# Order of ScalarE's copies and a split GpSimd row difference in the second convolution stage of a spectral and spatial attention kernel

### What is the reference?

```python
def qkv(w1x1, b1x1, w3, w5):
    t = _conv(x, w1x1, b1x1)
    return jnp.concatenate([_conv(t, w3, pad=1, groups=groups), _conv(t, w5, pad=2, groups=groups)], axis=1)
...
attn_s = jax.nn.softmax(jnp.einsum('bhcn,bhdn->bhcd', q_s, k_s) * temp_s[None], axis=-1)
out_s = jnp.einsum('bhcd,bhdn->bhcn', attn_s, v_s).reshape(b, c, h, w)
out_s_l = jnp.concatenate([_conv(x, c3_w, pad=1, groups=groups), _conv(x, c5_w, pad=2, groups=groups)], axis=1)
ssa = _conv(jnp.concatenate([out_s, out_s_l], axis=1), projs_w)
return fsa + ssa
...
x = x + _L0_conv_ref(_gn(x), ...)
x = x + _L1_conv_ref(_gn(x), ...)
```

### Which lines change?

In a block, ScalarE's third copy (`out_minus(j, 2)`) stands ahead of `points_high`, whose wait for TensorE's previous block is dropped. In the second convolution stage alone, GpSimd makes the first six rows of the row difference when the `form` before has ended, and the last four with an instruction of its own, which from the second block on waits until VectorE has made the unit's rows (`vf`). The first stage's row difference stays one instruction; the counts that `form` waits for follow.

```diff
-        s_sp = count("s_row_steps", 2 * NJ - 1)
+        s_sp = count("s_row_steps", 3 * NJ - 2)
...
                     if not is_last(j):
-                        form(vf, at0, j + 1, s_pf, s_lf, j + 1, n_steps=j + NJ + 1)
+                        form(vf, at0, j + 1, s_pf, s_lf, j + 1, n_steps=2 * j + NJ + 2)
...
                     out_minus(j, 0)
                     out_minus(j, 1)
+                    out_minus(j, 2)
                     if not is_last(j):
-                        act.wait_ge(s_ob.sem, s_ob.at(b, j * 4))
                         points_high(s_pf, s_hf, j + 1, 1 - par)
-                    out_minus(j, 2)
...
-                def steps(j):
-                    xrows = lambda r0, n_: xpad[:, bass.ds(j * 8 + r0, n_), :].rearrange("p r w -> p (r w)")
-                    nc.gpsimd.tensor_tensor(usual.steps[:, 0:10 * WP], xrows(2, 10), xrows(0, 10), ALU.subtract).then_inc(s_sp.sem, 1)
+                def steps(j, r0=0, n_rows=10):
+                    xrows = lambda r_, n_: xpad[:, bass.ds(j * 8 + r_, n_), :].rearrange("p r w -> p (r w)")
+                    nc.gpsimd.tensor_tensor(usual.steps[:, r0 * WP:(r0 + n_rows) * WP], xrows(r0 + 2, n_rows), xrows(r0, n_rows), ALU.subtract).then_inc(s_sp.sem, 1)
...
+                pool.wait_ge(s_pq.sem, s_pq.at(b, NJ))
+                steps(0)
+                pool.wait_ge(s_pf.sem, s_pf.at(b, 1))
+                steps(1, 0, 6)
+                steps(1, 6, 4)
+                with pool.Fori(2, NJ) as j:
+                    pool.wait_ge(s_pf.sem, s_pf.at(b, j))
+                    steps(j, 0, 6)
+                    pool.wait_ge(vf.sem, vf.at(b, j * OUT_STEP - OUT_STEP + FORM))
+                    steps(j, 6, 4)
```

More of the change, by code:

```diff
@@ L1982, in image @@
             def image(b):
-                def steps(j):
-                    xrows = lambda r0, n_: xpad[:, bass.ds(j * 8 + r0, n_), :].rearrange("p r w -> p (r w)")
-                    nc.gpsimd.tensor_tensor(usual.steps[:, 0:10 * WP], xrows(2, 10), xrows(0, 10), ALU.subtract).then_inc(s_sp.sem, 1)
+                def steps(j, r0=0, n_rows=10):
+                    xrows = lambda r_, n_: xpad[:, bass.ds(j * 8 + r_, n_), :].rearrange("p r w -> p (r w)")
+                    nc.gpsimd.tensor_tensor(usual.steps[:, r0 * WP:(r0 + n_rows) * WP], xrows(r0 + 2, n_rows), xrows(r0, n_rows), ALU.subtract).then_inc(s_sp.sem, 1)
                 pool.wait_ge(s_of.sem, s_of.at(b, NK))
[L1989 to L2000, removed]
+                pool.wait_ge(s_pq.sem, s_pq.at(b, 1))
+                steps(1)
+                with pool.Fori(2, NJ) as j:
+                    pool.wait_ge(s_pq.sem, s_pq.at(b, j))
+                    steps(j)
+                pool.wait_ge(s_pq.sem, s_pq.at(b, NJ))
[3 more added lines that the diff above has]
+                steps(1, 6, 4)
+                with pool.Fori(2, NJ) as j:
+                    pool.wait_ge(s_pf.sem, s_pf.at(b, j))
+                    steps(j, 0, 6)
+                    pool.wait_ge(vf.sem, vf.at(b, j * OUT_STEP - OUT_STEP + FORM))
+                    steps(j, 6, 4)
             with pool.Fori(0, B) as b:
```

### Where does the old version spend its time?

How to read it: one execution, slowest core, us unless ns; L and a number is a source line. 1 busy time by engine, 2 the same in 40 slices (tenths; PEclk the granted TensorE clock), 3 DMA queues, 4 the chain that set the end, 5 groups by cost and what they waited for, 6 DMA issues and landing times.

```text
span 22967.4 us, 318013 instructions
## 1 busy us (share of the span) xinstructions
PE 20376.4 (89%) x97601; PEld 11618.6 (51%) x97601; DVE 19709.6 (86%) x25881; ACT 13584.2 (59%) x20743; POOL 13074.6 (57%) x4861
## 2 busy tenths in 40 slices
PE   4989998999999999888888888888888888888888
PEld 3777777777777777533333333333333333333333
DVE  4767676767676767899999999999999999999999
ACT  2434343434343434477777777777777777777776
POOL 0000000000000000499999999999999999999998
PEclk7999999999999999999999999999999999999999
DMA  3131414141414131444444444444444444444444
GB/s 98 64 117 63 119 61 120 61 121 60 122 59 123 57 117 48 157 167 167 193 167 167 192 168 167 193 167 167 194 167 167 194 167 167 193 167 167 189 167 165
DMA packets 1136131, 3206.91 MB, mean 140 GB/s; under 512 B 345769, under 2 KB 617530, under 8 KB 850106
## 3 DMA queue, kind: packets, MB, share of 16 engines
q1 hardware_dynamic: 1135546, 3199.60, 37.8%
HBM read 2900.83 MB, written 298.46 MB: 139 GB/s over the span
## 4 chain that ended last, share of the span: by engine, by line
PE 36%; DVE 9%; issue 7%; ACT 4%; DMA 2%; DVEq 0%; ACTq 0%; SPq 0%; POOL 0%; POOLq 0%
PE yp L2303 18%; PE pj L2259 9%; DVE hid L2526 5%; DVE hid L2532 3%; PE pj L2288 2%; PE pj L2318 2%; PE pj L2276 2%; PE pj L2267 2%; PE yp L2295 2%; ACT t L2385 1%; DVE delta L2568 1%; DMA bc<-bc_rows 1%; ACT xn L2399 1%; ACT du L2433 1%; ACT du L2441 1%
## 5 line engine op out<-in xcount | busy, mean ns | idle before, releaser
L2634 POOL TENSOR_TENSOR hid<-hid,bc 128x2048 f32<-128x2048 f32 x2048 | 7809.2, 3813 | 924.5 <-DVE carry L2540 921.6
L2303 PE MATMUL yp<-hid,ident 128*128 128x512 f32 x16384 | 7353.9, 598 | 435.9 <-POOL hid L2634 435.9
L1986 POOL TENSOR_TENSOR work<-xpad 128x1320 f32 (+1 forms) x248 | 740.5, 2986 | 8658.6 <-DVE work L1028 4927.8
L2303 PEld LDWEIGHTS yp<-hid,ident 128*128 128x128 f32 x16384 | 3042.8, 189 | 4640.7 <-issue 3962.0
L2526 DVE TENSOR_TENSOR_SCAN hid<-da,carry,t 128x512 f32<-128x512 f32 x3968 | 4858.0, 1266 | 110.9 <-DVE carry L2540 7.6
L2532 DVE TENSOR_TENSOR_SCAN hid<-t,carry,hid 128x512 f32<-128x512 f32 x3968 | 4829.0, 1259 | 31.2 <-ACT t L2374 29.9
L2627 POOL TENSOR_TENSOR hid<-bc,du 128x1024 f32<-128x1024 f32 x2048 | 4094.2, 1999 | 195.5 <-PE yp L2303 169.4
L1748 ACT ACTIVATE work<-bk 128x256 f32<-128x256 f32 (+2 forms) x3696 | 1624.0, 482 | 4348.2 <-PE bk L1367 4105.0
L2374 ACT ACTIVATE t<-delta,v_a 128x512 f32<-128x512 f32 x4096 | 2659.4, 681 | 1572.7 <-DVE hid L2532 1569.7
L2259 PE MATMUL pj<-xn,w_x 128*128 128x512 f32 x4096 | 2374.7, 734 | 1071.9 <-ACT xn L2399 1023.9
L2385 ACT ACTIVATE t<-bc 128x1024 f32<-128x1024 f32 x2048 | 2097.1, 1024 | 1446.5 <-DVE hid L2526 1396.2
(11 more groups left out here) (314 smaller groups left out, 21573.1 us busy)
## 6 DMA issues: line engine op xcount, KB each, us to landing
bc<-bc_rows SPq DMA_DIRECT2D x1024, 2048.0 KB, 7.1
work<-in_shift_d SPq DMA_DIRECT2D x256, 512.0 KB, 4.5
work<-in_x SPq DMA_DIRECT2D x256, 256.0 KB, 2.9
work<-in_x SPq DMA_DIRECT2D x128, 512.0 KB, 5.2
xpad<-in_x SPq DMA_DIRECT2D x32, 2048.0 KB, 12.3
gated<-work SPq DMA_DIRECT2D x256, 256.0 KB, 2.4
region<-gated SPq DMA_DIRECT2D x256, 256.0 KB, 2.7
region<-heads SPq DMA_DIRECT2D x1024, 64.0 KB, 2.3
```

The source lines that it names most:

```text
L2303: m = nc.tensor.matmul(yp[:, h, :], ident[:, :], hid[:, k % 4, n, :], start=False, stop=(g == G - 1 and n == 3), skip_group_check=True)
L2634: nc.gpsimd.tensor_tensor(hid[:, k % 4, :, :], hid[:, k % 4, :, :], bc[:, g, 1, :, :], ALU.mult).then_inc(s_hc.sem, 1)
```

### How fast was the old version?

| | before |
|---|---|
| time, median of 3 runs | 22984.36 us (22983.6 to 22986.4) |
| the profiled execution | 22969.19 us, span 22967.4 us |
| TensorE matmul busy | 20376.4 us (89%) |
| VectorE busy | 19709.6 us (86%) |
| ScalarE busy | 13584.2 us (59%) |
| GpSimd busy | 13074.6 us (57%) |

### What was expected?

VectorE paces the second convolution stage at 18.0 us per block until TensorE's 17.2 us bounds it; about 0.8 us x 15 blocks x 8 images = 96 us off 22984 gave 22890 us, range 22865 to 22950.

### What happened to the run time?

Change in run time: -0.54%.

The change takes the kernel from 22983.6 to 22857.41 us (medians of five runs each, 22852.21 to 22862.69 after); the ratio is 0.9946, with an interval of 0.9931 to 0.996. So it is faster by 126 us, and more so than the forecast of 22890 us, whose range ended at 22865 us.

What follows compares the result with a forecast made beforehand.

Steps and rivals of the forecast that it cites:

- The 1.25 us go: Second convolution stage, each block: VectorE's 1.25 us wait before the third pair vanishes, with the third bank copied earlier.
- The feared way to slower: GpSimd's second part slows VectorE's sum and statistics or delays the next form: 23044 us; slower by over 0.2% had 0.07.
- the floor that TensorE sets: Second convolution stage: VectorE would wait for TensorE's last banks, so the block period settles at 17.2 us.

### Why was the prediction right in direction and too small?

- **The main cause.** In the second convolution stage VectorE stood still 1.25 us per block, waiting for ScalarE's third copy. That wait is gone, and GpSimd's row difference hardly holds VectorE up in its place (0.11 us). A block takes 17.07 us on the average of all images where it took 18.01: 0.94 us for each of 120 blocks, 112.9 us of the 126 us measured. It takes both halves of the change together: ScalarE's third copy ahead of the high half, and GpSimd's row difference in two parts, the second only after the unit's rows. ScalarE's new order alone gave 22954.58 us beside 22974.58 before, the split alone 22980.79 us; neither is told apart from no change by its interval. The wait for TensorE that the change also drops decided nothing in the block read: TensorE had left that block for the next one at 1183.89, and the high half began at 1194.44, released by VectorE.
- **"The 1.25 us go" was right for the change, but for a reason that the prediction did not have, so in part by luck.** It put the gain down to ScalarE's order and took the split for harmless. VectorE's first join reads two inputs from SBUF, and was held up until GpSimd's row difference had ended: with ScalarE's new order alone it took 1.91 us instead of 0.68 and ended 0.55 us after GpSimd. Before the change the wait for ScalarE hid this, as the join began when GpSimd had just ended. By the prediction's reasoning the new order alone would have brought the whole gain; it brought 20 us.
- **A mechanism that fits.** The Trainium skill, "SBUF — State Buffer", in "Who interferes with whom", says that a VectorE instruction with two SBUF inputs contends with a GpSimd instruction that reads SBUF, and that one with at most one SBUF input, outside certain faster modes, does not. The traces agree on both: 1.91 against 0.68 us for the join, and 0.41 us for the pairs, which read a PSUM bank, with or without GpSimd beside them.
- **Why the place of the second part matters.** The first six rows take GpSimd 1.87 us and fit beside the pairs, but for 0.25 us that lengthen the first join by 0.11. The last four (1.31 us) wait until the unit's rows are made and run beside the sum, which also reads banks and keeps its 1.23 us. With the last four right behind the first six, the second join took 1.78 us instead of 0.68, and the kernel 22954.8 us, beside 22974.58 before. The feared way to slower, a sum slowed by GpSimd or a form that waits for it, did not come: GpSimd's second part ends at 1184.74, the form starts at 1187.44.
- **The step that failed in the number: the floor that TensorE sets.** The prediction let the period settle at TensorE's block of 17.2 us, measured to the modelled end of its last matmul, and took it from the average of 18.0 us: 0.8 us per block, 96 us. Both terms were off. From start to start an unbroken block takes 17.07 us (1182.13 to 1199.20), as the next block's first matmul begins before the modelled end of the last; the trace before showed this too, where the 90 matmuls that end at 1193.95 by the model were followed at 1193.78. And 18.0 us holds the short last block of the stage: the others took 18.15 us. Against 17.07 that is 1.08 us for 14 blocks, less the 1.0 us by which the last block became longer: some 14 us per image, 113 us in all. That 17.07 us is also the average over all images is partly chance, as four images have 16.99 and the others 17.13 to 17.16.
- **What was right about the floor.** TensorE is the next bound: it runs without a wait after the change, and VectorE waits for it. But VectorE is close behind: with two of TensorE's matmuls left out of each block (1.65 us of its busy time), TensorE began its blocks 16.91 us apart instead of 17.07, and waited 1.4 us for VectorE in each.
- **What is not accounted for.** With 113 us the time would have been 22871 us, inside the range given. What took it below the range is the other 13 us of the 126; the prediction put the rest of the kernel at nothing, and the traces show no place for them. The interval of the ratio reaches from 92 to 159 us saved. The kernel before is itself not one number: its profiled execution took 22969.19 us, and its median in the experiments was 22974.58, where it was 22983.6 beside the kernel after. The two traces differ by only 106.5 us; outside the stage the one after is 6 us longer. What falls to the medians' scatter and what to the rest of the kernel stays open.

### What carries over to other kernels?

An idle gap can have two causes at once, and the trace names only the one that ended last: look at what else was busy in the gap, and whether it could hold up the instruction behind it, before you book the gap as won. In this stage it paid to lay GpSimd's work on SBUF beside those VectorE instructions that read PSUM, and to cut it to fit between the others. Take an engine's floor from start to start of an unbroken stretch, not to a modelled end.

### What did the hardware show unexpectedly?

VectorE and GpSimd hold each other up, both ways. A join that began inside GpSimd's instruction ended 0.54 to 0.55 us after it in three kernels, however early it had begun (0.25 to 1.36 us before GpSimd's end), where a join alone takes 0.68 us. And GpSimd's second part, with a join at work as it began, took 0.44 us more.

The images after the change are not alike. TensorE waits 3.5 us before the stage's first full block in the first two images, yet the granted clock of that block's first 90 matmuls differs (stretch and length, busy times by engine, granted clock, DMA share and rate):

```profile
1164.98:1174.88 9.90, 9.90 (x90) 8.67 (x91) 9.53 (x17) 1.04 (x3) 1.30 (x1) 1.00 0.59 170
2297.87:2310.36 12.49, 12.49 (x91) 10.01 (x92) 12.12 (x24) 1.04 (x3) 2.11 (x2) 0.79 0.45 135
```

In the first image the block runs at the upper level (2.4 GHz, 1.00) throughout, in the second it is granted 0.79 on the average, between the levels of 1.2 and 2.4 GHz, and takes 2.6 us more. That is the difference between stages of 254.9 and of 257.4 us, and it holds for all eight: 1.00 in the four images with 254.9 us, 0.78 or 0.79 in the three with 257.4, and 0.85 in the one with 256.9. What decides it was not tried.
